# Attention and a state scan: one signal for the step's two products, more filler products beside the side work

**Profile.** The page is one execution under the profiler, slowest core; times in us unless marked ns, Lnnn a source line. Parts: engine busy times, 40 slices in busy tenths (PEclk is TensorE's granted clock), DMA queues, the critical chain, the costliest instruction groups (busy, mean ns, idle before and its releaser), DMA issues.

```text
span 246.8 us, 7544 instructions; the slowest of 8 cores (241.5 to 246.8 us)
## 1 busy us (share of the span) xinstructions
PE 204.7 (83%) x3363; PEld 124.9 (51%) x3363; DVE 77.5 (31%) x196; ACT 92.0 (37%) x339; POOL 27.7 (11%) x44
## 2 busy tenths in 40 slices
PE   6499239996095799798889899899799799999993
PEld 5499238795094798435453453443453442332221
DVE  0587614586036355122231221220220320210000
ACT  5266303967027147433223323333323323333330
POOL 2232810007000000102020010200200200200000
PEclk9999956999779799998879979979859979999999
DMA  4769994999939000000000000000000000000000
GB/s 104 195 154 260 149 170 82 129 185 133 133 64 128 1 3 3 3 3 3 3 3 6 22 3 25 3 3 24 3 3 24 3 3 25 3 0 24 24 0 21
DMA packets 12623, 13.09 MB, mean 53 GB/s; under 512 B 3632, under 2 KB 9392, under 8 KB 12592
## 3 DMA queue, kind: packets, MB, share of 16 engines
q1 hardware_dynamic: 12048, 12.10, 28.8%
q10 hardware_dynamic: 544, 0.52, 0.6%
HBM read 5.28 MB, written 1.05 MB: 26 GB/s over the span
## 4 chain that ended last, share of the span: by engine, by line
PE 60%; DMA 19%; ACT 9%; issue 5%; SPq 2%; DVE 2%; POOL 0%; DVEq 0%; ACTq 0%
PE unit L1082 20%; PE unit L1231 18%; DMA q_stack<-q_lo 16%; ACT yu L558 7%; DMA probs_exp<-in_L_xattn_W_qkv 3%; PE unit L926 3%; PE bank L1089 3%; PE bank L895 3%; PE bank L1071 2%; SPq L321 2%; PE bank L1020 2%; PE bank L1027 1%; ACT q_hi L464 1%; PE unit L798 1%; PE unit L948 1%
## 5 line engine op out<-in xcount | busy, mean ns | idle before, releaser
L558 ACT ACTIVATE yu<-unit 64x4 f32<-64x4 f32 x255 | 43.4, 170 | 97.8 <-PE unit L1231 97.8
L1231 PEld LDWEIGHTS unit<-yu,aT 128*32 128x32 f32 x1020 | 38.4, 112 | 81.8 <-ACT yu L558 80.9
L1082 PE MATMUL unit<-woT,aT 128*32 128x240 f32 (+1 forms) x260 | 73.1, 390 | 0.0
L1231 PE MATMUL unit<-yu,aT 128*32 128x4 f32 x1020 | 60.6, 186 | 10.0 <-DVE yu L743 0.6
L926 PE MATMUL unit<-k_stack,q_stack 96*128 96x256 f32 x64 | 12.5, 337 | 19.8 <-DMA q_stack<-q_lo 19.6
L693 DVE TENSOR_REDUCE neg_max<-unit 128x4 f32<-128x1024 f32 x16 | 19.1, 1221 | 25.7 <-PE unit L926 25.6
L1027 PE MATMUL bank<-v_aug,probs_exp 128*32 128x33 f32 x896 | 22.0, 204 | 0.2 <-issue 0.2
L926 PEld LDWEIGHTS unit<-k_stack,q_stack 96*128 96x128 f32 x64 | 10.3, 231 | 20.7 <-DMA q_stack<-q_lo 20.6
L401 POOL TENSOR_TENSOR rstd<-rstd,minus_half 128x1 f32<-128x1 f32 x8 | 4.4, 553 | 139.7 <-DVE rstd L733 139.7
L1082 PEld LDWEIGHTS unit<-woT,aT 128*32 128x32 f32 x260 | 19.8, 113 | 0.4
L485 ACT ACTIVATE probs_exp<-unit 128x1024 f32<-128x1024 f32 x16 | 15.4, 1026 | 0.5 <-PE unit L948 0.4
(11 more groups left out here) (152 smaller groups left out, 239.1 us busy)
## 6 DMA issues: line engine op xcount, KB each, us to landing
k_stack<-k_hi SPq DMA_DIRECT2D x8, 256.0 KB, 9.4
q_stack<-q_hi SPq DMA_DIRECT2D x8, 256.0 KB, 8.1
k_stack<-k_lo SPq DMA_DIRECT2D x4, 256.0 KB, 10.1
q_stack<-q_lo SPq DMA_DIRECT2D x4, 256.0 KB, 9.8
resid<-in_x SPq DMA_DIRECT2D x4, 256.0 KB, 8.8
out<-out_sb SPq DMA_DIRECT2D x8, 128.0 KB
probs_exp<-in_L_xattn_W_qkv SPq DMA_DIRECT2D x1, 768.0 KB, 8.4
x_in<-in_x SPq DMA_DIRECT2D x3, 256.0 KB, 5.9
```

The source lines that it names most:

```text
L558: act.activation(yu[0:S, t // TO, :, t % TO], z_bank, ACT.Silu).then_inc(y_ready, 1)
L1082: pe.matmul(clock_bank[:, 0:columns], aT2[:, 0:HD], woT[:, 0, 0:columns], start=True, stop=True, tile_position=(0, P - HD))
L1231: pe.matmul(z_bank[HD * i:HD * i + HD], aT2[:, HD * i:HD * i + HD], yu[:, (t - 1) // TO, :, (t - 1) % TO], start=True, stop=True, tile_pos ...
```

**Old kernel.**

| what | before |
|---|---|
| median of 3 runs | 247.55 us (246.93 to 247.73) |
| profiled execution, its own time | 248.81 us |
| its span, slowest core | 246.8 us |
| spans of the 8 cores | 241.5 to 246.8 us |
| mean granted TensorE clock of the cores | 0.898 to 0.918 |
| PE busy, share of the span | 204.7 us, 83% |
| the chain that ended last | PE 60%, DMA 19%, ACT 9%, issue 5% |

**Task.**

```python
x = _layernorm(builder_state, g1, beta1)
base_n = _layernorm(base_state, g1, beta1)
x = residual + _mha(x, base_n, W_qkv, b_qkv, W_o, b_o)      # 8 heads of 32, 256 tokens
residual = x
xn = _layernorm(x, g2, beta2)
U = (xn @ W_in.T + b_in) @ Bmat
def step(s, u_t):
    s = jax.nn.silu(s @ A.T) + u_t                           # state of 64, one step per token
    return (s, s)
_, states = jax.lax.scan(step, zeros, U.transpose(1, 0, 2))
x = residual + jnp.einsum('tbs,sh->bth', states, Cmat)
return x + (program_probs.mean(axis=1) @ W_prog.T + b_prog)[:, None, :]
```

**Modification.** The first of the step's two products no longer signals, and ScalarE waits for one signal per step. A filler product is put behind the pieces of side work: 160 columns behind each piece of values (the first tile's had 80), 96 behind turning, projection and output pieces. The scan-input pieces get none.

```diff
-                act.wait_ge(z_ready, 2 * t)
+                act.wait_ge(z_ready, t)
...
                 if 1 <= at < 9:
                     two_batches(1, 2, [at - 1])
-                    keep_clock_tiled(80)
+                    keep_clock_tiled(160)
                 elif at in (11, 12):
                     o_turned(1, at - 11)
+                    keep_clock_tiled(96)
                 elif 14 <= at < 18:
                     project(1, at - 14)
+                    keep_clock_tiled(96)
                 elif 18 <= at < 26:
                     one_head(2, at - 18)
+                    keep_clock_tiled(160)
                 elif at in (26, 27):
                     norm_turned(1, at - 26)
+                    keep_clock_tiled(96)
...
                 elif k < NK and 1 <= at < 5:
                     project(k, at - 1)
+                    keep_clock_tiled(96)
                 elif k < NK - 1 and 5 <= at < 13:
                     one_head(k + 1, at - 5)
+                    keep_clock_tiled(160)
                 elif k < NK and at in (13, 14):
                     norm_turned(k, at - 13)
+                    keep_clock_tiled(96)
...
                 for i in range(2):
-                    pe.matmul(z_bank[HD * i:HD * i + HD], aT2[:, HD * i:HD * i + HD], yu[:, (t - 1) // TO, :, (t - 1) % TO],
-                              start=True, stop=True, tile_position=(0, HD * i)).then_inc(z_ready, 1)
+                    z = pe.matmul(z_bank[HD * i:HD * i + HD], aT2[:, HD * i:HD * i + HD],
+                                  yu[:, (t - 1) // TO, :, (t - 1) % TO], start=True, stop=True, tile_position=(0, HD * i))
+                z.then_inc(z_ready, 1)
```

**After the run.** Faster: a run takes 3.2% less time than it did.

The kernel took 239.56 us (238.76 to 240.00) against 247.36 us before (246.93 to 247.73): a ratio of 0.968, 95% interval 0.965 to 0.971, or 7.8 us less. The profiled execution took 239.64 us, with a span of 237.6 us on its slowest core.

What follows compares the result with a forecast made beforehand. The prediction took the scan's serial chain of products, Silu, products to bound the kernel. It summed 247.55 - 4.5 (clock) + 0.5 (pieces not fitting) - 0.6 (signal) = 243.0 us, range 239.8 to 247.0.

Steps and rivals of the forecast that it cites:

- Where the change acts: In the scan, where one serial chain of products, Silu, products sets the end; an undisturbed full-clock step takes 0.52 us.
- The signal: In each scan step, one signal less may shorten the wait between product and Silu by 0 to 5 ns, about 0.6 us.
- The clock: In the scan, six clock falls after values pieces cost 4 to 5.5 us; fillers should prevent them, 4.5 us off.
- lost to something else: Over the scan's 254 steps, 139.8 us measured against 132.1 to 133.4 undisturbed: about 7 us lost, mostly to the clock.
- What the fillers cost: In the scan's values pieces, fillers should be issued before the next step; 0.5 us added for pieces not quite fitting.
- The way to the other side: In the scan, clock still falls and longer half-speed pieces add about 0.15 us to some 25 steps: 251 us; slower 0.13.

**Why the prediction was too small.**

The prediction had the way right and the size wrong: 243.0 us (239.8 to 247.0) against 239.56 us, 4.6 us of gain by its own sum against 7.8 us.

**Where the change acts.** It was read as the serial chain of the scan, products, Silu, products. That holds: the scan went from 138.3 to 130.1 us (mean over cores, first to last Silu), and the work ahead of it did not move.

**The signal, the main cause and the failed step.** The prediction gave the removed signal "0 to 5 ns a step, about 0.6 us in all", with no row behind it. It measured 25 ns: the median step went from 0.527 to 0.502 us, and 254 steps of that would be 6.4 us. With the one signal alone and no filler added, the scan took 132.5 us, 5.8 us less than the kernel before, while the clock still fell; the rest was lost in a few steps that grew, the scan-input one at full clock from 0.54 to 0.59 us among them. With the fillers alone and both signals kept, the step stayed at 0.528 us and the kernel took 244.9 us. With the first product signalling a semaphore of its own that nobody reads, the step took 0.528 us and the kernel 245.8 us, so a signal just ahead of the awaited one delays what waits for it, whichever semaphore it raises. The Trainium skill, page "TensorE: Matmul & The Clock Gate", section "The cost: per-tile semaphore tail", says that increments of tiles' matmuls serialize, at about 26 ns each, and that one on the last tile is enough since matmuls end in program order. By that figure it would be 254 x 26.3 ns = 6.7 us, an estimate from the page; this case's traces agree, with 25 ns a step.

The rows of before could not have priced this term: both signals hide in the 0.36 us that ScalarE waits. They did show that a serial step of some 0.52 us was made 255 times, so that each 10 ns in it is worth 2.5 us. A term multiplied like that needs a price, or a range wide enough to hold what it might be.

**The clock.** The prediction said that the granted clock falls after each run of values pieces, that the filler would hold it, and took 4.5 us off. The mechanism is right: windows that averaged 0.58 to 0.74 of full clock are at 1.00, and the fillers beside values are the ones that do it. Its size was somewhat less. Adding those fillers alone to the one signal took the scan from 132.5 to 128.95 us, 3.6 us. The 4.5 us had been read from the slowest core of the profiled run, whose scan had 23.9 us at the low clock and took 139.8 us, where the eight cores' means were 18.4 us and 138.3 us. Two of its readings were a little off and did not decide the outcome: 16 and not 17 Silus start between 175 and 185 us, and a step at full clock takes 0.527 us and not 0.52 to 0.525, so that about 6 us and not 7 were lost to something else on that core.

**What the fillers cost.** The prediction allowed 0.5 us for pieces that do not fit in their step. The pieces do fit: a values piece with its filler takes a step of 0.502 us (median), the same as a plain one. But the 96-column fillers cost 1.15 us in the scan (128.95 us without, 130.1 us with them), in a few steps in which TensorE stands still, up to 0.85 us each, most likely for its next block of instructions, and in a somewhat longer wait at one projection step (0.99 us, 0.86 us without them). They bought no clock, which was at 1.00 without them. The whole kernel was not faster without them (240.5 us), so this loss is shown for the scan alone.

So the scan's 8.2 us are 5.8 from the signal and 3.6 from the clock, less 1.15 given back.

**The way to the other side.** It was that the clock would still fall and the longer pieces would drag at half speed, for 251 us. The clock did not fall on any core during the scan, so this never came into play.

**What to carry to other kernels.**

In a serial loop, count the signals that go out just ahead of the one that is awaited: here the last product's signal was enough, and the one taken away, 25 ns a step, was worth 5.8 us of the scan, 2.4% of the kernel. Filler helped only where the clock fell: read the granted clock per stretch and try it there first, since elsewhere it bought no clock here and only added instructions. And when a step is repeated hundreds of times, price its small terms before its rare large ones.

**What the runs showed of the hardware.**

- A signal of TensorE on a semaphore that no engine waits for delayed the Silu that waits for the next signal as much as one on the same semaphore: 0.25 us from the second product's start to the Silu in both cases, 0.22 to 0.23 us with neither.
- Values products of 33 columns in four column groups were followed by a fall of the granted clock, in a window of 0.74 in which TensorE showed as busy for 4.00 of 5 us; the first tile's, with 80 columns of filler, showed as busy for 3.98 of 5 us and ran at 1.00, so the busy row does not tell the two apart. With 160 columns behind them all ran at 1.00.
- Values steps stalled by 0.2 to 0.85 us with nothing released that the profile shows, and all 73 such pauses in the six traces stand at TensorE records whose numbers differ by multiples of 256, 1.2 to 1.6 us after the end of the latest instruction packet; the 256 records before each of them had taken 3.1 to 4.0 us, against up to 9 us for others. The instruction queue moved 28 packets instead of 26. No packet was under way during the stalls of core 0 at 125.5 and 141 us. That TensorE waits there for its next instructions fits all of this; no run changed only that.
- The busy row and the chain of waits mislead here as well: after the change TensorE shows 5.00 of 5 us busy and the chain runs through the fillers for 30% of the span, yet the median step is the same 0.502 us with a filler of 240 columns, with values and 160, and with a projection piece and 96.
